# The null key's product in the output stages contracts over 128 rows instead of 16

**Profiler page.** How to read it: one execution, slowest core, us unless ns; L and a number is a source line. 1 busy time by engine, 2 the same in 40 slices (tenths; PEclk the granted TensorE clock), 3 DMA queues, 4 the chain that set the end, 5 groups by cost and what they waited for, 6 DMA issues and landing times. The chain is left out here.

```text
span 2208.7 us, 46539 instructions
## 1 busy us (share of the span) xinstructions
PE 1987.9 (90%) x16730; PEld 1480.8 (67%) x16730; DVE 1136.2 (51%) x3399; ACT 962.4 (44%) x2533; POOL 601.9 (27%) x911
## 2 busy tenths in 40 slices
PE   6999999988999999699988976998899999959995
PEld 3477777755677777466655655884567776749995
DVE  5388882275888833200015555117578883343333
ACT  1388882145888832111112331214588883211111
POOL 2022220067111104411115343115711111343331
PEclk9999999999999999799998986999999999979997
DMA  3174523000633221333221563631010004131114
GB/s 111 34 231 148 164 83 101 0 10 1 186 117 117 60 78 35 106 110 109 100 86 65 158 188 110 207 127 51 1 42 22 21 12 154 41 126 49 49 47 131
DMA packets 158563, 197.93 MB, mean 90 GB/s; under 512 B 15443, under 2 KB 132142, under 8 KB 158348
## 3 DMA queue, kind: packets, MB, share of 16 engines
q1 hardware_dynamic: 146732, 168.83, 24.7%
q0 software_dynamic: 11616, 26.26, 3.3%
HBM read 120.33 MB, written 88.64 MB: 95 GB/s over the span
## 5 line engine op out<-in xcount | busy, mean ns | idle before, releaser
L1017 ACT ACTIVATE att_pr<-all_h,att_nmax 128x128 f32<-128x128 f32 (+3 forms) x768 | 420.9, 552 | 41.7 <-DVE att_nmax L968 41.7
L1083 PEld LDWEIGHTS att_t_ps<-all_ident,att_pr 64*128 64x128 f32 x3840 | 162.6, 138 | 103.7 <-issue 48.4
L1279 PE MATMUL out_y_ps<-outw_wo,mem_qt 128*128 128x256 f32 x768 | 180.0, 388 | 0.0
L1083 PE MATMUL att_t_ps<-all_ident,att_pr 64*128 64x64 f32 x3840 | 169.6, 223 | 10.4 <-DVE att_pt L979 10.3
L1981 PE MATMUL exp_f_h_ps<-exp_f_xs_t,cw_f_w 128*128 128x512 f32 (+1 forms) x512 | 173.1, 498 | 1.5 <-DVE exp_f_xs_t L2019 1.5
L1993 PE MATMUL exp_f_y_ps<-cw_f_w,exp_f_hid 128*128 128x256 f32 x768 | 168.4, 379 | 0.0
L979 DVE COPY att_pt<-att_t_ps 128x1024 f32<-128x1024 f32 (+2 forms) x168 | 166.5, 991 | 0.0
L1279 PEld LDWEIGHTS out_y_ps<-outw_wo,mem_qt 128*128 128x128 f32 x768 | 145.5, 194 | 25.2 <-issue 6.2
L1993 PEld LDWEIGHTS exp_f_y_ps<-cw_f_w,exp_f_hid 128*128 128x128 f32 x768 | 144.8, 190 | 19.5 <-issue 0.5
L2049 ACT ACTIVATE exp_f_hid<-exp_f_h_ps 128x512 f32<-128x512 f32 (+1 forms) x128 | 62.4, 490 | 216.5 <-PE exp_f_h_ps L1981 213.5
L2202 PEld LDWEIGHTS til_f_ab_ps<-til_f_xs_t,til_f_now 128*128 128x128 f32 x1248 | 147.6, 194 | 5.2 <-DVE til_f_xs_t L2269 3.2
(11 more groups left out here) (402 smaller groups left out, 3941.7 us busy)
## 6 DMA issues: line engine op xcount, KB each, us to landing
sorted_c<-all_zero SPq DMA_DIRECT2D x8, 2056.0 KB, 13.5
sorted_f<-all_zero SPq DMA_DIRECT2D x8, 2056.0 KB, 11.2
cw_f_w<-in_L_ffn_w_dram SPq DMA_DIRECT2D x16, 1024.0 KB, 8.5
cw_f_w<-in_L_ffn_W_dram SPq DMA_DIRECT2D x12, 1024.0 KB
band<-rev SPq DMA_DIRECT2D x2, 4096.0 KB, 18.5
tw_f_wab<-in_L_ffn_w_dram SPq DMA_DIRECT2D x2, 4096.0 KB, 19.7
com_f_rows<-expert_f SPq DMA_DIRECT2D x12, 512.0 KB, 6.5
tw_c_xs<-sorted_c SPq DMA_DIRECT2D x39, 128.5 KB
```

Source lines behind the costliest of these rows:

```text
L1017: nc.scalar.activation(pr[u % 4][:, hh, at], sc[u % 4][:, hh, at], ACT.Exp, scale=-1.0, bias=nmax[:, b + k, q, h:h + 1], accum_out=rsum[:, ...
L1083: last = nc.tensor.transpose(t_ps[e % 2][:, half, (q + 1) * (n * hh + k) + kb, :], pr[u % 4][d, hh, at:at + P], c.ident[d, d])
L1279: nc.tensor.matmul(y_ps[b % 2][:, q, :], c.out_t[:, p, P * at:P * (at + 1)], wo[:, p, :], start=(p == 0), stop=False)
```

**Old kernel.**

| what | value |
|---|---|
| time, median of 3 runs | 2209.53 us (2209.43 to 2210.51) |
| span of the profiled execution | 2208.7 us |
| busy: PE, PEld | 1987.9 us (90%), 1480.8 us (67%) |
| busy: DVE, ACT, POOL | 1136.2 (51%), 962.4 (44%), 601.9 us (27%) |
| `out_y_ps` from `wo`, L1279, PE | x768, 388 ns each, 180.0 us busy (matmuls overlap) |
| 350 to 440 us, in the first output stage: PE, DVE, ACT, POOL | 89.22, 19.74, 13.03, 5.08 us of 90.00 |
| 1851 to 1933 us, in the third output stage: PE, DVE, ACT, POOL | 81.03, 23.58, 16.50, 23.35 us of 82.00 |

**Task.**

```python
nv = jnp.broadcast_to(null_kv[1], (b, 1, DIM_HEAD))
v = jnp.concatenate([nv, v], axis=1)
...
attn = jax.nn.softmax(sim, axis=-1)
out = jnp.einsum('bhij,bjd->bhid', attn, v)
out = out.transpose(0, 2, 1, 3).reshape(b, n, HEADS * DIM_HEAD)
return ln(out @ Wout, g_out)
```

**Modification.**

`null_w` and `pn_t` get 128 partitions where they had 16. GpSimd fills both with zeros at the start of the stage. ScalarE writes their first 16 partitions as before, the first time after the fill. The ninth product then takes all 128 partitions of both, so 112 of its rows multiply zeros by zeros. Its columns and the place of its result are unchanged.

```diff
--- before.py
+++ after.py
@@ -1142,13 +1142,13 @@
     tapered = L > B
     wo, g, null_v, loaded = ow.wo, ow.g, ow.null_v, ow.loaded
     null_cols = m.sb("null_cols", [P, HP, H])
-    null_w = m.sb("null_w", [H, D])
-    pn_t = m.sb("pn_t", [H, 2, S])
+    null_w = m.sb("null_w", [P, D])
+    pn_t = m.sb("pn_t", [P, 2, S])
     stats, mv = m.sb("stats", [P, QT, 6]), m.sb("mv", [P, 2, QT, 2])
     y_ps = [m.ps(f"y_ps{n}", [P, QT, D]) for n in range(2)]
     two_banks = m.ps("two_banks", [P, KD, S])
     pn_ps, nw_ps = two_banks[:, 0, :], two_banks[:, 1, 0:D]
-    cleared, cols_ready, nw_ready, nw_copied = (m.sem(x) for x in ("cleared", "cols_ready", "nw_ready", "nw_copied"))
+    cleared, padded, cols_ready, nw_ready, nw_copied = (m.sem(x) for x in ("cleared", "padded", "cols_ready", "nw_ready", "nw_copied"))
     pn_ready, pn_copied, y_ready, centred, h_ready, link_s = (m.sem(x) for x in ("pn_ready", "pn_copied", "y_ready", "centred", "h_ready", "link"))
     mv_ready, rooting, rstd_ready = m.sem("mv_ready"), m.sem("rooting"), m.sem("rstd_ready")
     part = next_part(stack, two_banks[:, 1, :], h_ready, ow)
@@ -1167,6 +1167,8 @@
     @block.gpsimd
     def _(pool):
         pool.memset(null_cols[:], 0.0).then_inc(cleared, 1)
+        pool.memset(null_w[:], 0.0).then_inc(padded, 1)
+        pool.memset(pn_t[:], 0.0).then_inc(padded, 1)
         part.pool_first(pool)
         def root(b):
             pool.wait_ge(mv_ready, end[b])
@@ -1191,7 +1193,7 @@
             a.wait_ge(pn_ready, b + 1)
             if b >= 2:
                 a.wait_ge(y_ready, b - 1)
-            nc.scalar.activation(pn_t[:, b % 2, 0:P * width[b]], pn_ps[0:H, 0:P * width[b]], ACT.Copy).then_inc(pn_copied, 1)
+            nc.scalar.activation(pn_t[0:H, b % 2, 0:P * width[b]], pn_ps[0:H, 0:P * width[b]], ACT.Copy).then_inc(pn_copied, 1)
 
         def scale_rows(b):
             a.wait_ge(rstd_ready, b + 1)
@@ -1200,7 +1202,8 @@
                 nc.scalar.activation(c.h[:, first[b] + t, :], c.h[:, first[b] + t, :], ACT.Copy, scale=mv[:, b % 2, t, 1:2]).then_inc(h_ready, 1)
 
         a.wait_ge(nw_ready, 1)
-        nc.scalar.activation(null_w[:], nw_ps[0:H, :], ACT.Copy).then_inc(nw_copied, 1)
+        a.wait_ge(padded, 2)
+        nc.scalar.activation(null_w[0:H, :], nw_ps[0:H, :], ACT.Copy).then_inc(nw_copied, 1)
         take_pn(0)
         for b in range(L):
             if b:
```

**Estimate beforehand.** TensorE was taken to bound the output stages, busy 81.03 of 82.00 us. Borders of 48 products at 0.44 us gave 21 us, less 4 us waiting, fills nothing: 2209.5 - 17 = 2192.5 us, between 2187 and 2200 us.

**Effect.** Faster: a run takes 0.85% less time than it did.

The changed kernel takes 2191.39 us (median of 4 runs, 2184.57 to 2195.39), beside 2209.48 us before (4 runs, 2208.86 to 2210.51). The medians differ by 18.1 us. The ratio of the runs is 0.9915, with a 95% interval of 0.9901 to 0.9929. In a second comparison, on a chip whose kernel before took 2208.08 us, it took 2194.64 us, ratio 0.9938 (0.9916 to 0.9960). The profiled execution is the fastest of the first four, with a span of 2182.4 us, so the two profiles lie further apart (26.3 us) than the medians.

The account below looks back on a forecast made before the run.

Parts of the forecast that it names:

- The rival that the pauses came from the operands: Ninth product's borders: operands, not row count, cause the pauses; nothing moves, 2209.5 us; chance 0.06 for within 0.2%.
- That zero rows cost nothing: Padded ninth product on TensorE: added zero rows cost nothing, since the pace goes by columns.
- weight loads that don't run beside the matmuls before them when the row count changes: Borders of the 16-row product: loads not overlapped with running matmuls, PEld idle 0.33 us at each border.
- 0.44 us for each of 48 products: Ninth products in the output stages: about 0.44 us at the two borders of each, 48 products, 21 us.
- 1.49 us for seven loads: Inside the eight 128-row products: seven weight loads take 1.49 us, 0.213 us apart; eighteen would take 3.83 us.
- The tile that was read: One output tile's nine products, 18 matmuls, from 1856.10 to 1860.38 us: 4.28 us.
- took off 4 us by judgement: Three output stages: some gain returns as TensorE waiting, mainly for ScalarE's scaled rows; 4 us taken off.
- counted them as nothing: GpSimd's fills: at most 2 us per stage, some 4 us before ScalarE writes there, so no cost.
- The strongest way to slower: TensorE's clock: pauses keep it granted, gapless stages lose it longer; about 5 us loss, 2214 us; slower has chance 0.02.

Follow-up runs that it names:

- the run with the thin products: Changed kernel plus two zero products of 128 rows and 8 columns per tile, ahead of the ninth; 2207.87 us, ratio 1.0004 to the kernel before.

**Why the prediction was right.**

The forecast was 2192.5 us, 17 us less; measured were 2191.39 us, 18.1 us less, and 13.4 us less in the second comparison.

**The main cause.** The ninth product of each tile, over 16 rows, stood between products over 128 rows, and at each of its two borders TensorE's next weight load waited 0.33 us, where in a run of equal products it follows the last load at once. With the product over 128 rows, 112 of them zeros, both pauses are gone. A tile directly behind another tile takes 3.89 us instead of 4.28. Over the 48 tiles the pace alone brings about 17 us, as counted below. With the same fills and buffers but the product over 16 rows the tile took 4.28 us and the kernel 2206.13 us, beside 2207.76 before. With 64 rows it was 4.28 us and 2206.17 us. With the 16-row product issued twice the second cost 0.43 us, as a full one does, and there was still one pair of pauses per tile. So it is the change between 128 rows and fewer that costs, not the short product, and not whether it has 16 rows or 64. The rival that the pauses came from the operands is refuted by the run with the same fills and buffers. That zero rows cost nothing also held: the 128-row product's loads come 0.216 us apart like the rest.

The prediction read the pauses as weight loads that don't run beside the matmuls before them when the row count changes. No run was made to test that reading. One row fits it: behind a product of only 8 rows and 8 columns the next 128-row loads follow after 0.02 us, so a change of rows behind a very short product costs next to nothing.

The Trainium skill, page "TensorE: Matmul & The Clock Gate", section "Step-by-step: what each phase is for", says that a matmul's throughput is set by the columns that stream in, one per cycle, and that the row count doesn't matter for the weight load. The 0.43 us of the second 16-row product agree, and so do the loads themselves, 0.182 us over 16 rows and 0.190 over 128 in the kernel before (medians); these sentences say nothing of the 0.33 us at the borders.

**The size of the gain per tile.** The prediction put it at 0.44 us for each of 48 products, 21 us in all. That was too much in two ways. One is the pace of full products, read as 1.49 us for seven loads divided by seven, 0.213 us. The 1.49 us end with the seventh load itself, which takes 0.19 us, so the pace is (1.49 - 0.19) / 6 = 0.217 us, and eighteen of them make 3.9 us, as then measured. The other is that one tile was taken for all. The tile that was read stands directly behind another 16-row product and so begins with one of the pauses; such tiles gain 0.39 us. Some 30 of the 48 stand behind turns or other 128-row products: most of them took 4.17 us and take 3.89, and what follows their ninth product gains from 0.01 to 0.11 us. Comparing the two profiles group by group, without waits, the parts that ran at the upper clock in both are 16.5 us shorter, and the pauses in the slow tiles and beside them add about 0.5. That makes about 17 us, 0.35 us per product.

**What comes back as waiting.** The prediction took off 4 us by judgement for the places where TensorE waits for ScalarE's scaled rows. Those waits grew by 1.7 us, from 7.3 to 9.0, and one wait for VectorE's selection (the router's choice) in the third stage by 0.7 us. The mechanism was right, its size half of what was taken off.

**What the fills cost.** The prediction counted them as nothing, since they end long before ScalarE writes into the filled tiles. That step failed: it looked only at the reader of the filled tiles and not at what else runs beside them. VectorE copies the null value into `null_cols` at that moment, TensorE waits for it to begin, and the copies stretched from 0.53 us to 1.09 us in the third stage, ending with the fill. TensorE waited 1.9 us longer over the three stages. With the fills moved behind the copies, the copies took 0.37 us and the stages were 0.80, 0.72 and 0.71 us shorter. The Trainium skill, page "SBUF — State Buffer", section "Who interferes with whom", says that VectorE copies in a two-port mode and GpSimd exclude each other for a whole instruction. The trace agrees in part: a copy of 64x8 elements took up to 0.956 us beside a fill of up to 0.98 us, and at most 0.172 us in the run with the late fills. But the first copy of the third stage took only 0.173 us although the fill of `null_w` still shows for 0.15 us of it, and no run shows whether these copies use that mode.

**The granted clock.** The strongest way to slower was that the pauses let TensorE keep its upper clock and gapless stages would lose it. The opposite is seen. In the kernel before, three tiles of the second and third output stage ran for a part of their time at the lower of the two levels (mean granted clock 0.70 to 0.74 of 2.4 GHz, the lower level being 1.2) and took 5.10, 5.01 and 4.84 us for the eight products instead of 3.62, together 4.1 us. Short products and turns, most of them just before these tiles, ran at a granted clock of 0.50 to 0.67 and took about 1.2 us longer. After the change no tile ran slow. The count of slow tiles over all eight profiles is 3, 2, 3 and 4 in the four kernels with a 16- or 64-row product, and none in the four profiles with 128 rows. So part of the gain goes together with the change of rows through the clock, but that the one causes the other is not shown: these are single profiles. Why it should is open too. The profile with short 128-row products in place of the pauses had no slow tile either, which speaks against the reading that TensorE merely has less to multiply.

**The sum for the profiled pair of 2208.7 and 2182.4 us.** In the output stages: 17.0 us for the pace, 4.1 for the slow tiles and 1.2 for the short work, less 1.9 for `null_cols`, 1.7 for the scaled rows and 0.5 for the selection (0.7 more in the third stage, 0.2 less in the second), and 1.7 more because one row of 16 matmuls at the start of the first stage ran 3.61 us instead of 5.30. That makes 19.9 us; the windows show 20.0. A second profile of the changed kernel, with such a row slow in all three stages, showed 16.7 us where the same sum gives 16.5. Pace and waits alone come to 17.0 - 4.1 = 13 us, an estimate of the gain without the clock; the two comparisons measured 18.1 and 13.4.

So the mechanism was right, and that the sum of 17 us came out so close was partly luck: it had 4 us too much for the pace and 2 us too much waiting taken off, and it had at nothing both the fills, which cost 1.9 us, and what the clock gave back, 5 to 7 us in the profiled pair.

The remaining 6.3 us of that pair lie outside the stages and are scatter. The clock has a part in it: nineteen runs of the kernel before on another chip spread from 2204.42 us to 2212.20 us, with mean granted clocks of 0.952 and 0.949 at those ends. It isn't all of it: 2.2 us of the 6.3 lie ahead of the first output stage, where the granted clock is 1.00 in both profiles.

**What to carry to other kernels.**

Where a short product stands in a run of full ones, compare the pace of the starts across it with the pace inside the run. If the weight loads show a pause on both sides, padding the short operand with zero rows can take away both pauses; here it cost TensorE nothing. Here 64 rows were no better than 16; the rows had to be those of the neighbours. Read the gain on every kind of neighbour that the product has, not on one tile: 0.39 us behind another tile became 0.35 us on average. Put the fills that this needs where no copy of VectorE runs that another engine waits for.

**What the runs showed of the hardware.**

- A product over 64 rows among products over 128 (256 columns each) paid the same two pauses of 0.33 us as one over 16 rows. Two 16-row products in a row paid none between them, and an 8-row one behind a 16-row one paid none either: its loads follow at once, at 1875.42 us after loads that end at 1875.38. Behind the 64-row product the 8-row loads did wait 0.33 us.

The loads behind the doubled 16-row product:

```profile
1874.98 0.40 PEld L1286 LDWEIGHTS out_y_ps<-out_null_w,out_pn_t 16*128 16x128 f32 x2
1875.42 0.35 PEld L1696 LDWEIGHTS turn_f_both<-all_ident,rw_f_wr_rows 8*128 8x128 f32 x2
```

and behind the 64-row one:

```profile
1861.05 0.29 PEld L1289 LDWEIGHTS out_y_ps<-out_null_w,out_pn_t 64*128 64x128 f32 x2 [0.33 <-issue]
1861.68 0.20 PEld L1699 LDWEIGHTS turn_f_both<-all_ident,rw_f_wr_rows 8*128 8x128 f32 x2 [0.33 <-issue]
```

- Behind the 8-row product, whose matmuls have only 8 columns, the next 128-row loads did not wait, though they had waited 0.33 us in front of it. In the run with the thin products:

```profile
1863.45 0.20 PEld L1700 LDWEIGHTS turn_f_both<-all_ident,rw_f_wr_rows 8*128 8x128 f32 x2 [0.33 <-issue]
1863.67 0.32 PEld L1274 LDWEIGHTS out_two_banks<-all_ident,mem_p_null 128*16 128x16 f32 x4
```

- A GpSimd fill of 128x1024 elements took 0.95 to 0.98 us. A VectorE copy of 64x8 elements took up to 0.956 us beside it, and at most 0.172 us in the run with the late fills. In the kernel before, beside GpSimd's short index instructions of 0.14 to 0.23 us, the two copies of the third stage took 0.215 and 0.285 us.
- Slow tiles (4.8 to 5.3 us instead of 3.6, a part of it at the lower clock) in the later output stages: 2 to 4 in each of four kernels with a product of fewer rows, none in four profiles (three kernels) without. This is a count over single profiles and not a cause shown.
